# A decoder layer in one kernel: first expert gates staged through SBUF, second router earlier, last experts in quarters, residual of half the tokens on VectorE

## The diff under test

- **Staged first gates.** For items 0 and 1 DVE copies bank 2 to `sl` and bank 3 to `act` (`staged_gate`, `staged_up`), and the Silu reads `sl`. So `gate(1)`, `up(1)`, `gate(2)` and `up(2)` wait for the copies. ACT's `silu_of(0)` moves from step 16 to behind all of the steps. PE does `gate(2)` and `up(2)` ahead of `down(0)`. POOL's three `high_part_of` go to ACT.
- **Second router earlier.** `logits_rows(1)` stands behind item 5 on ACT instead of 6; `weights_by_expert(1)` in PE's iteration 6 instead of 7; `weight_rows(1)` behind item 7 instead of 9. `exponents(1)` goes from ACT to POOL, as e to the power of 128x32 numbers. The compares of `two_largest` are split over items 6 and 7, and `selected_weights(1)` follows `low_part_of(7)`.
- **Last experts in quarters.** The last two experts of the second half are done on 256 tokens at a time: 20 items, the last four half as wide. The second half's accumulators get a bank each (7, 1, 4, 0), and statistics start by tile.
- **End.** ACT normalises tiles 4 and 5 (`BY_ACT`), with one more small POOL instruction for each.
- **Residual.** `residual(0)` and `residual(2)` leave PE; DVE adds x to the accumulator in `token_statistics` for tiles 0 to 3 and works on from SBUF.

```diff
...
+        NI, STAGED, BY_ACT = 2 * NE + 4, 2, (4, 5)
+
         def order(i):
-            return expert(i % (NE + 1)), i // (NE + 1)
+
+            if i <= NE:
+                return i, 0, 512
+            if i < 2 * NE:
+                return i - (NE + 1), 512, 512
+            return NE - 1 + i % 2, 512 + 256 * ((i - 2 * NE) // 2), 256
+
+        def routing(i):
+
+            ei, t0, nt = order(i)
+            j = ei - 1 + NE * (t0 // 512)
+            return j, slice(t0 % 512, t0 % 512 + nt)
 
...
+        ACC = ((5, 0), (5, D), (6, 0), (6, D), (7, 0), (1, 0), (4, 0), (0, 0))
+
+        def acc(t):
+            return bank[:, ACC[t][0], ACC[t][1]:ACC[t][1] + D]
+
         HIGH, LOW = (0, 3), (2, 1)
...
-            def high_part_of(i):
-                pool.wait_ge(f_act, done(i))
-                wait_free(pool, f_dn, i, 3)
-                g.tensor_copy(act_r(i, 0), act[:, i % 2]).then_inc(f_ahi, 1)
-
             a_step(-2, -2)
             def x_first():
                 pool.wait_ge(ld_f, 48)
...
                 pool.wait_ge(f_var, done(t))
-                rstd_of(fmv[:, t, 1:2], 1, frstd[:, t:t + 1]).then_inc(f_rstd, 1)
-
-            high_part_of(0)
+                if t in BY_ACT:
+                    link(rstd_of(fmv[:, t, 1:2], 1, frstd[:, t:t + 1]))
+                    g.tensor_scalar(fnmr[:, t:t + 1], fmv[:, t, 0:1], half[:, 3:4], frstd[:, t:t + 1], ALU.mult, ALU.mult).then_inc(f_rstd, 1)
+                else:
+                    rstd_of(fmv[:, t, 1:2], 1, frstd[:, t:t + 1]).then_inc(f_rstd, 1)
+
             norm_factors(6)
-            high_part_of(1)
-            high_part_of(2)
+            normalised(6)
             norm_factors(7)
-            normalised(6)
             normalised(7)
+            pool.wait_ge(f_lsub, done(1))
+            g.tensor_tensor(ex[:].rearrange("p t e -> p (t e)"), half[:, 4:5].to_broadcast((P, HT * NE)),
+                            lg[:].rearrange("p t e -> p (t e)"), ALU.pow).then_inc(f_exp, 1)
             for t in range(NPAIR):
                 token_rstd(t)
 
...
             def silu_of(i):
-                sc.wait_ge(f_g, done(i))
+                nt = order(i)[2]
+                if i < STAGED:
+                    sc.wait_ge(f_pg, done(i))
+                    g = sl[:, i % 2]
+                else:
+                    sc.wait_ge(f_g, done(i))
+                    g = bank[:, GATE, 0:nt]
                 wait_free(sc, f_act, i, 2)
-                a.activation(sl[:, i % 2], bank[:, GATE, :], ACT.Silu).then_inc(f_silu, 1)
+                a.activation(sl[:, i % 2, 0:nt], g, ACT.Silu).then_inc(f_silu, 1)
...
                     exponents(0)
-                if (m, t) == (B, 0):
-                    silu_of(0)
                 if (m, t) == (B, 5):
                     weight_rows(0)
 
             all_steps(a_step, x_early, x_step, x_first)
             transposed_values(6, 4)
             gathered_values(B - 1)
+            silu_of(0)
             silu_of(1)
             scaled(5)
+            high_part_of(0)
+            silu_of(2)
             h_high(5, 4)
+            high_part_of(1)
             transposed_values(7, 7)
+            high_part_of(2)
             scaled(6)
-            silu_of(2)
+            silu_of(3)
             h_high(6, 4)
-            silu_of(3)
             scaled(7)
             high_part_of(3)
+            silu_of(4)
             h_high(7, 4)
-            for i in range(4, NI):
+            high_part_of(4)
+            for i in range(5, NI):
                 silu_of(i)
                 high_part_of(i)
-                if i == 6:
+                if i == 5:
                     logits_rows(1)
-                    exponents(1)
-                if i == 9:
+                if i == 7:
                     weight_rows(1)
+            for t in BY_ACT:
+                sc.wait_ge(f_rstd, done(t))
+                a.activation(fy[:, t], acc(t), ACT.Identity, bias=fnmr[:, t:t + 1], scale=frstd[:, t:t + 1]).then_inc(f_oa, 1)
 
 
         @block.vector
...
 
+            def staged_gate(i):
+
+                ve.wait_ge(f_g, done(i))
+                v.tensor_copy(sl[:, i], bank[:, GATE, :]).then_inc(f_pg, 1)
+
+            def staged_up(i):
+
+                ve.wait_ge(f_u, done(i))
+                v.tensor_copy(act[:, i], bank[:, UP, :]).then_inc(f_pu, 1)
+
             def product(i):
 
+                ei, _, nt = order(i)
+                gs, u = sl[:, i % 2, 0:nt], act[:, i % 2, 0:nt]
                 ve.wait_ge(f_silu, done(i))
-                if order(i)[0] != NE:
+                if ei:
+                    j, tok = routing(i)
                     wait_wb(ve, i)
-                    v.tensor_tensor(sl[:, i % 2], sl[:, i % 2], wb[:, (i - 1 - i // (NE + 1)) % NW], ALU.mult).then_inc(f_sw, 1)
-                    ve.wait_ge(f_sw, i - i // (NE + 1))
-                ve.wait_ge(f_u, done(i))
+                    v.tensor_tensor(gs, gs, wb[:, j % NW, tok], ALU.mult).then_inc(f_sw, 1)
+                    ve.wait_ge(f_sw, i - i // (NE + 1) if i < 2 * NE else i - 1)
+                if i < STAGED:
+                    ve.wait_ge(f_pu, done(i))
+                else:
+                    ve.wait_ge(f_u, done(i))
+                    u = bank[:, UP, 0:nt]
...
+                v.tensor_tensor(act[:, i % 2, 0:nt], u, gs, ALU.mult).then_inc(f_act, 1)
 
             def low_part_of(i):
+                nt = order(i)[2]
                 ve.wait_ge(f_ahi, done(i))
-                v.tensor_tensor(act_r(i, 1), act[:, i % 2], act_r(i, 0).bitcast(F32), ALU.subtract).then_inc(f_alo, 1)
-
-            def item(i):
-                product(i)
-                low_part_of(i)
+                v.tensor_tensor(act_r(i, 1)[:, 0:nt], act[:, i % 2, 0:nt], act_r(i, 0)[:, 0:nt].bitcast(F32), ALU.subtract).then_inc(f_alo, 1)
 
             def logits_less_maximum(hf):
...
+                for e in range(first, end):
                     if e > 0:
                         v.tensor_tensor(ahead[:, :, e, 0:e], lg[:, :, 0:e], lg[:, :, e:e + 1].to_broadcast((P, HT, e)), ALU.is_ge)
                     last = v.tensor_tensor(ahead[:, :, e, e:NE], lg[:, :, e:NE], lg[:, :, e:e + 1].to_broadcast((P, HT, NE - e)),
                                            ALU.is_gt)
-                link(last)
-                link(v.tensor_reduce(rank[:], ahead[:], AX.X, ALU.add))
+                last.then_inc(f_cmp, 1)
+
+            def ranks(hf):
+                ve.wait_ge(f_cmp, (1, 3)[hf])
+                v.tensor_reduce(rank[:], ahead[:], AX.X, ALU.add).then_inc(f_rank, 1)
+
+            def selected_weights(hf):
+                ve.wait_ge(f_rank, done(hf))
                 ve.wait_ge(f_exp, done(hf))
                 link(v.scalar_tensor_tensor(wsel[:], rank[:], 2.0, ex[:], ALU.is_lt, ALU.mult))
                 link(v.tensor_reduce(wsum[:], wsel[:], AX.X, ALU.add))
...
             def token_statistics(t):
-                hf = t // HT
-                if t % HT < 2:
-                    ve.wait_ge(f_sum, done(hf))
+                if t < 2:
+                    ve.wait_ge(f_sum, done(0))
+                elif t < HT:
+                    ve.wait_ge(f_dn, done(NE))
+                elif t % 2 == 0:
+                    ve.wait_ge(f_sum, done((t - 2) // 2))
                 else:
-                    ve.wait_ge(f_dn, done((NE + 1) * hf + NE))
-                link(v.bn_stats(fstats[:, t], bank[:, ACC[t // 2], D * (t % 2):D * (t % 2) + D]))
+                    ve.wait_ge(f_dn, done(2 * NE + t - HT))
+                rows = acc(t)
+                if t < HT:
+                    ve.wait_ge(x_x2, done(t))
+                    rows = fy[:, t]
+                    link(v.tensor_tensor(rows, acc(t), x_sb[:, t], ALU.add))
+                link(v.bn_stats(fstats[:, t], rows))
                 v.bn_aggr(fmv[:, t], fstats[:, t]).then_inc(f_var, 1)
...
+                    compared(0, 0, NE)
+                    ranks(0)
+                    selected_weights(0)
+                if (m, t) == (B, 2):
+                    staged_gate(0)
+                    staged_up(0)
 
...
+            staged_gate(1)
+            summed(6)
+            staged_up(1)
+            product(0)
+            normalised_values(B - 1, 7)
             low_part_of(0)
-            summed(6)
-            normalised_values(B - 1, 7)
             product(1)
             h_low(5, 4)
             low_part_of(1)
             product(2)
+            low_part_of(2)
+            summed(7)
+            product(3)
             h_low(6, 4)
-            summed(7)
-            low_part_of(2)
...
+            low_part_of(3)
+            product(4)
             h_low(7, 4)
-            for i in range(4, NI):
-                item(i)
...
                     logits_less_maximum(1)
-                    two_largest(1)
+                    compared(1, 0, NE // 2)
+                if i == 7:
+                    compared(1, NE // 2, NE)
+                    ranks(1)
+                low_part_of(i)
+                if i == 7:
```

(78 more changed lines are left out.)

33 lines of the change are left out of this document (17 added, 16 removed).

## The program it belongs to

```python
h = rmsnorm(x) * rms_weight
probs = softmax(h @ router_w)                 # 8 experts
topv, topi = top_k(probs, 2); topv /= topv.sum()
g, u = h @ w_gate[e], h @ w_up[e]             # 256 -> 128 for each expert
moe = sum_e weight[t, e] * ((silu(g) * u) @ w_down[e])
sh  = (silu(h @ sw_gate) * (h @ sw_up)) @ sw_down   # the shared expert
x = layernorm(x + moe + sh)
```

## Where the time went without the edit

| | us |
|---|---|
| median of 3 runs | 317.9 (317.65 to 318.07) |
| the profiled execution, its own time | 317.73 |
| its span in the trace | 315.9 |

### Its profile

How to read it: one execution, slowest core, us unless ns; L and a number is a source line. 1 busy time by engine, 2 the same in 40 slices (tenths; PEclk the granted TensorE clock), 3 DMA queues, 4 the chain that set the end, 5 groups by cost and what they waited for, 6 DMA issues and landing times.

```text
span 315.9 us, 6178 instructions
## 1 busy us (share of the span) xinstructions
PE 286.0 (91%) x2246; PEld 191.4 (61%) x2246; DVE 205.4 (65%) x443; ACT 152.9 (48%) x321; POOL 124.9 (40%) x206
## 2 busy tenths in 40 slices
PE   2997989988599999999999999997899889999991
PEld 1445867764265555555555455553578678888891
DVE  6427767856667788887979897541375573367535
ACT  1116845550145767676767777675533263133220
POOL 7067258742492939374747221300445000011003
PEclk9999999997759999999999999996999999999999
DMA  7928600244031232232322300000412100413101
GB/s 220 368 52 255 218 2 1 106 150 116 2 133 52 101 87 103 84 120 68 114 75 101 86 2 4 3 2 0 135 47 56 35 0 0 145 63 96 35 0 66
DMA packets 19665, 26.09 MB, mean 83 GB/s; under 512 B 3284, under 2 KB 13956, under 8 KB 19636
## 3 DMA queue, kind: packets, MB, share of 16 engines
q1 hardware_dynamic: 19636, 25.71, 25.7%
HBM read 20.11 MB, written 5.42 MB: 81 GB/s over the span
## 4 chain that ended last, share of the span: by engine, by line
PE 69%; DVE 10%; POOL 8%; issue 6%; ACT 3%; DMA 2%; SPq 0%; POOLq 0%; DVEq 0%; ACTq 0%
PE bank L1139 8%; PE bank L1201 8%; PE bank L1149 7%; PE bank L985 7%; PE bank L1075 6%; PE bank L897 5%; PE bank L1001 4%; DVE b_nmax L749 4%; PE bank L1085 4%; PE bank L912 3%; PE bank L922 2%; POOL b_w_lo L484 2%; PE bank L962 2%; PE bank L937 2%; PE bank L948 2%
## 5 line engine op out<-in xcount | busy, mean ns | idle before, releaser
L749 DVE TENSOR_REDUCE b_nmax<-bank 128x2 f32<-128x512 f32 x128 | 83.1, 686 | 22.3 <-PE bank L1075 22.1
L573 ACT ACTIVATE b_px<-bank 128x512 f32<-128x512 f32 x128 | 75.0, 599 | 44.4 <-PE bank L1085 43.9
L1075 PE MATMUL bank<-b_kmx,b_qs 64*128 64x512 f32 x128 | 53.8, 496 | 4.1 <-DVE b_nmax L749 2.2
L1085 PE MATMUL bank<-b_qs,b_kmx 64*128 64x256 f32 x256 | 54.0, 330 | 2.9 <-ACT b_px L573 2.4
L985 PE MATMUL bank<-b_px,b_vst 128*32 128x256 f32 x512 | 42.2, 402 | 0.0
L1075 PEld LDWEIGHTS bank<-b_kmx,b_qs 64*128 64x128 f32 x128 | 24.1, 195 | 25.9 <-DVE b_nmax L749 15.1
L1085 PEld LDWEIGHTS bank<-b_qs,b_kmx 64*128 64x128 f32 x256 | 35.1, 193 | 6.5 <-ACT b_px L573 3.4
L406 POOL TENSOR_TENSOR b_xst<-b_mv,b_half 128x1 f32<-128x1 f32 x16 | 3.4, 213 | 64.2 <-DVE b_mv L694 64.2
L1201 PE MATMUL bank<-b_w_hi,b_kmx 128*128 128x256 f32 x144 | 27.1, 287 | 0.9 <-DVE b_kmx L809 0.9
L406 POOL TENSOR_TENSOR b_frstd<-b_fmv,b_half 128x1 f32<-128x1 f32 x8 | 1.5, 191 | 65.2 <-DVE b_fmv L845 65.2
L430 POOL TENSOR_TENSOR b_roped<-b_rope 128x256 f32<-128x256 f32 x16 | 11.7, 729 | 33.6 <-DVE b_rope L738 33.6
(11 more groups left out here) (130 smaller groups left out, 537.1 us busy)
## 6 DMA issues: line engine op xcount, KB each, us to landing
xscr<-b_hilo SPq DMA_DIRECT2D x8, 512.0 KB, 2.8
b_cx<-wrows SPq DMA_DIRECT2D x16, 256.0 KB, 3.4
b_qs<-xscr SPq DMA_DIRECT2D x24, 128.0 KB, 2.7
b_kmx<-xscr SPq DMA_DIRECT2D x48, 64.0 KB, 2.5
w_raw<-in_wgu SPq DMA_DIRECT2D x9, 256.0 KB, 4.2
w_raw<-in_wdn SPq DMA_DIRECT2D x9, 128.0 KB, 4.4
a_xT<-in_xT SPq DMA_DIRECT2D x2, 512.0 KB, 5.9
b_x<-in_x SPq DMA_DIRECT2D x1, 1024.0 KB, 11.3
```

Source lines behind the costliest of these rows:

```text
L573: a.activation(px[:, tb // 4, S2_HEAD[tb % 4]].rearrange("p c q -> p (c q)"), bank[:, 5 + tb % 2, :], ACT.Exp, scale=float(XD) ** -0.5).th ...
L749: v.tensor_reduce(nmax[:, (k + 1) % 2, c, 2 * hp + gr::4], bank[:, 2 + t % 2, :].rearrange("p (h k) -> p h k", h=2), AX.X, ALU.max, negate ...
L1075: mm(bank[:, 2 + t % 2, :], qs[r, b % NSLOT, gr, P * c:P * c + P], kmx[r, b % NSLOT, gr].rearrange("p e k -> p (e k)"), start=True, stop=T ...
L1085: last = mm(bank[:, 5 + tb % 2, D * c:D * c + D], kmx[r, s, gr, j % 2, P * c:P * c + P], qs[r, s, gr, :], start=True, stop=True, skip_grou ...
```

## Expected

TensorE, busy 91% of the span, was taken as the bound, with 210 to 235 us the expensive stretch. Gains 5.7 + 1.8 + 1.7 - 0.1 + 1.0 = 10.1 gave 307.7 us, range 304.8 to 313.5.

## Measured

The edit saved 3.3% of the run time.

The changed kernel takes 307.48 us (median, 307.22 to 307.55), the kernel before beside it 317.77 (317.64 to 318.07): ratio 0.967, interval 0.966 to 0.969. Forecast: 307.7.

The account below looks back on a forecast made before the run.

Parts of the forecast that it names:

- Part 1: First router's end and first items: table loads, idle gap and low clock go, less new waits of 1.3; gain 5.7 us.
- the stretch: 210 to 235 us, around the first router's end: 3.6 us idle plus 3.4 of low clock, so 7.0 could come back.
- The new waits: TensorE at output_rows(7) for ACT's copy, 0.95 us, and at transposed_h(7) for scaled(7), 0.3; taken as 1.3, bounds 0 to 3.6.
- The walk: Stepping through the engines' instruction lists with profiled durations for the first items; it put down(0)'s end at 226.5, ACT's copy at 227.4.
- Part 2: Second router: the 1.97 us wait for logits_by_token(1) goes, up(9) waits 0.15; gain 1.8 us.
- The window of the power: Second router: 6.1 us from DVE's logit differences to low_part_of(7)'s end, in which GpSimd's power stays hidden.
- Neither bound: Cost of GpSimd's 32-column power: lower 0.62 us, upper 11.7 or, further still, 17.6; taken as 0.6 to 4, hidden.
- the dear power: Rival, second router: power of 11.7 us is 5.6 too long, clock falls 3.4 more, total 316.7 us; chance 0.13.
- a worst case of 2.6: Second router: with full exclusion by DVE's two-SBUF-operand instructions, 3.5 us in all, GpSimd's power has only 2.6 us.
- the power from which the change would be slower: Rival, selected_weights(1) waits for GpSimd: kernel slower from a power of 13.5 us; at 17.6, 322.6 us; chance 0.07.
- Part 3: Residual: eight identity products leave TensorE's path, DVE's additions cost 0, at most 0.6; gain 1.7 us.
- Part 4: Quarters and end: quarters cost 0.1 us, DVE's last row comes 3.4 behind TensorE's end instead of 4.48; end gain 1.0.

Follow-up runs that it names:

- the first part alone: Changed kernel with only staged gates, new order of first items and high parts on ScalarE; second router, residual, items and end as before: 312.25 us, ratio 0.983.

## Looking back

### Why the prediction was right, point by point

**Part 1, predicted 5.7, measured 6.3.** The 7.0 that the stretch could give back was right: 3.6 idle and 3.4 of the low clock. (The 3.4 belong to that one trace; with the same gap two others lost 1.5 to 1.6 less.) The new waits were the right two, in the right places, but 0.47 and 0.17 where I had 0.95 and 0.3. The walk's times are those of the trace of before; the changed kernel's trace is 1.35 later at the first `logits_by_token`. From its timeline, `product(1)` and ACT's copy:

```profile
226.66 0.69 DVE L855 TENSOR_TENSOR b_hilo<-b_hilo 128x512 f32<-128x512 f32 x1
```

```profile
227.91 0.36 ACT L625 COPY b_ont<-bank 128x256 f32<-128x256 f32 x1
```

With the 1.35 taken off, `down(0)` (to 227.86) ends at 226.5, where the walk had it. `product(1)` (to 227.35) ends at 226.0 and not 226.4, ACT's copy (to 228.27) at 226.9 and not 227.4. So TensorE came as in the walk, and VectorE and with it ScalarE were some 0.45 earlier; I did not look for the row that made it so. By the medians the part is 5.6, so 5.7 lies between the two readings.

**Part 2, predicted 1.8, measured 2.0 less some 0.1 later.** The wait went. The window of the power was 6.1 by the walk and is 6.15 in the trace of the changed kernel (differences ready at 247.76, low part of item 7 done at 253.91).

```profile
247.57 0.19 DVE L866 TENSOR_TENSOR b_lg<-bank,b_lmax 128x32 f32<-128x32 f32 x1
...
247.84 5.43 POOL L528 TENSOR_TENSOR b_ex<-b_half,b_lg 128x32 f32<-128x32 f32 x1 [11.60 <-DVE b_lg L866]
...
253.83 0.18 DVE L885 SCALAR_TENSOR_TENSOR b_wsel<-b_rank,b_ex 128x32 f32<-128x32 f32 x1
```

The price of the power was wrong: I took 0.6 to 4 us and it is 5.43. The step that failed is "the row nearest in width is the addition; the power's own extra may be paid once". It is not: each column costs 0.157, eighty times the addition's 2 ns. Neither bound was near. The power ended at 253.27 and had 0.56 us to spare, so the forecast's 0.13 for the dear power was too small a chance for what was known. The estimate from the rate that the Trainium skill gives (GPSIMD Engine Reference, section 3.1), 0.6 us, fails by the measurement likewise; it is a rate for adds, and this case's power of 32 columns is nine times as dear in all. The exclusion by VectorE's instructions with two SBUF operands, for which I left a worst case of 2.6, did not touch the long power: 5.43 beside some 2.8 us of such instructions (the second low part began 0.04 before the power's end), against 0.55 + 31 x 0.157 = 5.42 from the line. One sum of the rivals is off: the power from which the change would be slower is 12.9 us (6.1 + 10.2 - 3.4), not 13.5.

**Part 3, predicted 1.7, measured 1.71** by its reversal in the traces, and 1.6 between those runs' medians (309.45 less 307.86).

**Part 4, predicted 0.9 with the quarters' cost, measured 1.55 less 0.14.** The chain was the right one, 4.1 us of GpSimd (4.05 in the trace). Its start was 0.4 early of mine, so some piece of the walk was too slow. In the trace low part and statistics of 256 columns take 0.42 each and the high part 0.41; the forecast doesn't give its own figures for them, so which one was off stays open.

**What the sum did not hold.** The parts that were seen give 11.5, not 10.1. The total is nevertheless 10.2, because the trace of before reached 210 us faster than the one after, by 1.35. This is scatter of the early part, not of the change: the first `logits_by_token` stands at 207.25 in the trace of before, at 208.45 to 209.28 in three other kernels with the old experts, and at 207.92 to 209.95 in ten with the new ones; the changed kernel alone has 208.60 and 209.95. The granted clock is a large part of it. Its mean in 20 to 32 us and in 70 to 104 us is 1.00 and 0.75 in the trace of before, 0.86 and 0.75 in the changed kernel's, 1.00 and 0.65 in its second one. From each of these traces to the next that is 3.4 us more at half clock, or 1.7 of time, where the difference is 1.35. It is not all, since the trace with tile 5 on VectorE has 1.00 and 0.65 too and stands at 208.57. So 307.48 hits 307.7 by two errors that cancel: the parts were 1.4 too small, and I took the early part of one profiled execution for granted.

### What to carry to other kernels

A wait of some 2 us of TensorE costs itself and, in some executions, 1.5 to 3.4 us more by the clock behind it. Fill or remove every such wait: with one of two filled, the clock still fell behind the other. Work that looks hidden behind a long instruction has a margin that can be computed from the lists of both engines; price the instruction itself by its width before relying on it. Where one engine's small instructions form the end's chain, start them earlier: that was worth 1.3, one of them less 0.33.

### What the runs showed of the hardware

- A power on GpSimd costs 0.551 us for one column and 0.157 for each further one, of 128 partitions, in a straight line up to 32.
- A one-column power took 0.97 to 1.04 us in place of 0.551 where VectorE's product with two SBUF operands had begun just before it, in the changed kernel's items 10 to 13:

```profile
272.82 0.69 DVE L847 TENSOR_TENSOR b_hilo<-b_hilo,b_cx 128x512 f32<-128x512 f32 x1
...
272.95 0.97 POOL L428 TENSOR_TENSOR b_frstd<-b_frstd,b_half 128x1 f32<-128x1 f32 x1
```

  It ends 0.41 behind the product, as a small instruction of GpSimd is held up in the earlier trace rows.
- The long power is held up in the same way, and only at its start. In the changed kernel a low part (0.67) and a weight product (0.69) of VectorE began while it ran; they took their usual time, and it took 5.43. So did the first of the two powers in the experiment with the power twice. The second of them began inside a low part and took 0.41 more:

```profile
253.39 0.68 DVE L862 TENSOR_TENSOR b_kmx<-b_hilo,b_kmx 128x512 fp32r<-128x512 f32 x1
```

```profile
253.52 5.84 POOL L530 TENSOR_TENSOR b_ex<-b_half,b_lg 128x32 f32<-128x32 f32 x1
```

  It ends 5.29 behind the low part, that is 0.14 less than its own 5.43; the one-column power ends 0.41 behind, 0.14 less than its 0.55. So in these rows a power that begins inside such an instruction gets going 0.14 before its end, at both widths, and one that is under way is not stopped by the next.
- Behind the same gap of 2.0 us the clock stayed at 2.4 GHz in the traces of before and of the first part alone, and fell to 1.2 in two others. The low stretch behind the 2.4 us gap was 7 us long in the trace of before and 3.4 in two others.
